# Where the stored part of y gets its scale, bias and maximum in the second pass

## The edit

GpSimd's scale and bias of a stored tile (L613) goes away, with its wait for the DMA. ScalarE does scale, bias and maximum of that tile in place, as the last instruction of the same piece of its own list. VectorE's addition of x no longer takes the maximum with zero.

```diff
--- before.py
+++ after.py
@@ -528,7 +528,7 @@
                 xk = xbuf[:, h, :, cols(k)]
                 dve.wait_ge(bn_spill_ready, CT * (NSP * j + spill + 1))
                 dve.wait_ge(x_in[h][k], 16 * (PAIRS + j + 1))
-                v.scalar_tensor_tensor(xk, y_sb[:, spill % YS], 0.0, xk, ALU.max, ALU.add).then_inc(added_spill, 1)
+                v.tensor_tensor(xk, y_sb[:, spill % YS], xk, ALU.add).then_inc(added_spill, 1)
 
             def pair2(j, first=False, last=False):
                 for l in range(U):
@@ -605,30 +605,15 @@
             pair(PAIRS - 1, last=True)
 
 
-            def bn_spilled(j, spill, ot, first):
-
-                slot = spill % YS
-                if first and spill == 0 and ot == 0:
-                    pool.wait_ge(bn_ready, 1)
-                p.tensor_scalar(y_sb[:, slot, ot, :], y_sb[:, slot, ot, :], bn_a[:, ot:ot + 1],
-                                bn_b[:, ot:ot + 1], ALU.mult, ALU.add).then_inc(bn_spill_ready, 1)
-
             def pair2(j, first=False, last=False):
                 for r in range(NF):
                     n = NF * j + r
                     pool.wait_ge(sum_hi2_ready, n + 1)
                     p.tensor_tensor(split[:, r % SPLITS, 1, CT:], x_sum2[:, r % 2], split[:, r % SPLITS, 0, CT:],
                                     ALU.subtract).then_inc(sum_lo2_ready, 1)
-                    for spill, l in enumerate(SPILLED):
-                        if r == FORMED.index(l - 1) + 1 - CT:
-                            pool.wait_ge(y_back[spill % YS], 16 * (YT * j + spill // YS + 1))
                     pool.wait_ge(lo2_ready, n + 1)
                     p.tensor_tensor(split[:, r % SPLITS, 1, CH:CT], g2[:, r % 2, CH:],
                                     split[:, r % SPLITS, 0, CH:CT], ALU.subtract).then_inc(lo3_ready, 1)
-                    for spill, l in enumerate(SPILLED):
-                        ot = r - (FORMED.index(l - 1) + 1 - CT)
-                        if 0 <= ot < CT:
-                            bn_spilled(j, spill, ot, first)
 
             pair2(0, first=True)
             with pool.Fori(1, PAIRS - 1) as j:
@@ -745,6 +730,17 @@
                     a.activation(ps, ps, ACT.Relu, bias=bn_b[:, ot:ot + 1],
                                  scale=bn_a[:, ot:ot + 1]).then_inc(relu_ready, 1)
 
+            def relu_spilled(j, r):
+
+                for spill, l in enumerate(SPILLED):
+                    ot = r - (FORMED.index(l - 1) + 1 - CT)
+                    if 0 <= ot < CT:
+                        if ot == 0:
+                            act.wait_ge(y_back[spill % YS], 16 * (YT * j + spill // YS + 1))
+                        yt = y_sb[:, spill % YS, ot, :]
+                        a.activation(yt, yt, ACT.Relu, bias=bn_b[:, ot:ot + 1],
+                                     scale=bn_a[:, ot:ot + 1]).then_inc(bn_spill_ready, 1)
+
             def pair2(j, first=False, last=False):
                 for r in range(NF):
                     before2, r_before2 = j + (r - 2) // NF, (r - 2) % NF
@@ -758,6 +754,11 @@
                     make_hi2(j, r)
                     if not (first and r < 2):
                         relu(before2, r_before2, 1)
+                    if first and r == 2:
+                        relu_spilled(j, 0)
+                        relu_spilled(j, 1)
+                    if not (first and r < 2):
+                        relu_spilled(j, r)
                     if first and r == 0:
                         act.wait_ge(bvar_ready, 1)
                         a.activation(b_std[:, :], b_var[:, :], ACT.Sqrt).then_inc(bstd_ready, 1)
```

## The computation

```python
kernel = conv[:, 0, 0][idx]                      # idx = arange(512)[None] + arange(512)[:, None]
out = jnp.einsum('bchw,oc->bohw', gn(x), kernel)
mean = jnp.mean(out, axis=(0, 2, 3), keepdims=True)
var = jnp.var(out, axis=(0, 2, 3), keepdims=True)
out = (out - mean) * jax.lax.rsqrt(var + EPS)
out = out * gamma[None, :, None, None] + beta[None, :, None, None]
return x + jax.nn.relu(out)
```

## Baseline

| what | value |
|---|---|
| median of 3 runs | 3050.41 us (3049.79 to 3059.65) |
| the profiled execution, time | 3058.74 us |
| the profiled execution, span | 3056.8 us |
| busy over the span: TensorE, VectorE, ScalarE, GpSimd | 2894.2, 2912.5, 2577.7, 2296.8 us |
| granted TensorE clock, mean | 0.995 |
| 2000 to 2500 us (second pass), VectorE busy | 495.92 us |

### Its profile

How to read it: one execution, slowest core, us unless ns; L and a number is a source line. 1 busy time by engine, 2 the same in 40 slices (tenths; PEclk the granted TensorE clock), 3 DMA queues, 4 the chain that set the end, 5 groups by cost and what they waited for, 6 DMA issues and landing times. The chain is left out here.

```text
span 3056.8 us, 51569 instructions
## 1 busy us (share of the span) xinstructions
PE 2894.2 (95%) x15239; PEld 1486.8 (49%) x15239; DVE 2912.5 (95%) x4578; ACT 2577.7 (84%) x3459; POOL 2296.8 (75%) x1188
## 2 busy tenths in 40 slices
PE   4999999999999999999998999999999999999998
PEld 2555555555555555555553444444444444444444
DVE  7999999999989999999958999999999999999998
ACT  4888888888888888888886888888888888888887
POOL 3988998998998999888994666665655666665665
PEclk9999999999999999999999999999999999999999
DMA  6444444444444444444444899889989888998895
GB/s 228 159 138 154 145 155 145 155 156 143 156 144 156 144 156 156 144 152 137 162 150 155 286 318 324 302 299 324 317 291 316 316 310 299 318 320 300 300 323 205
DMA packets 365564, 677.00 MB, mean 221 GB/s; under 512 B 12880, under 2 KB 357072, under 8 KB 365520
## 3 DMA queue, kind: packets, MB, share of 16 engines
q1 hardware_dynamic: 365520, 676.45, 65.3%
HBM read 441.52 MB, written 234.88 MB: 221 GB/s over the span
## 5 line engine op out<-in xcount | busy, mean ns | idle before, releaser
L801 PE MATMUL y_ps<-split,d_hi 128*128 128x448 f16 x3136 | 1109.6, 354 | 100.0 <-DVE y_ps L515 93.1
L802 PE MATMUL y_ps<-split,d_hi 128*128 128x448 f16 x3136 | 1108.8, 354 | 0.0
L803 PE MATMUL y_ps<-split,d_lo 128*128 128x448 f16 x3136 | 1108.5, 353 | 0.0
L626 POOL TENSOR_TENSOR split<-work,split 128x896 f16<-128x896 f32 x192 | 417.3, 2173 | 553.9 <-DVE split L507 553.9
L657 ACT ACTIVATE xbuf<-xbuf,coef 128x448 f32<-128x448 f32 x896 | 608.6, 753 | 0.0
L584 POOL TENSOR_TENSOR work<-xbuf 128x896 f32<-128x896 f32 x224 | 497.5, 2221 | 83.8 <-ACT xbuf L657 83.8
L598 POOL TENSOR_TENSOR split<-xbuf,split 128x896 f16<-128x896 f32 x224 | 526.1, 2349 | 0.0
L801 PE MATMUL y_ps<-split,w_hi 128*128 128x448 f16 x1472 | 520.1, 353 | 6.1 <-DVE y_stats L364 6.0
L364 DVE BATCH_NORM_STATS2 y_stats<-y_ps 128x6 f32<-128x448 f32 x896 | 516.2, 610 | 4.1 <-PE y_ps L803 4.1
L801 PEld LDWEIGHTS y_ps<-split,d_hi 128*128 128x128 f16 x3136 | 311.6, 99 | 427.2 <-DVE y_ps L515 141.1
L802 PE MATMUL y_ps<-split,w_hi 128*128 128x448 f16 x1472 | 519.3, 353 | 0.0
(11 more groups left out here) (89 smaller groups left out, 3636.7 us busy)
## 6 DMA issues: line engine op xcount, KB each, us to landing
xbuf<-x SPq DMA_DIRECT2D x448, 896.0 KB, 6.5
out<-xbuf SPq DMA_DIRECT2D x224, 896.0 KB, 5.1
y_scratch<-y_sb SPq DMA_DIRECT2D x32, 896.0 KB, 4.3
y_sb<-y_scratch SPq DMA_DIRECT2D x32, 896.0 KB, 6.7
work<-conv SPq DMA_DIRECT2D x1, 511.5 KB, 7.8
work<-conv SPq DMA_DIRECT2D x1, 448.0 KB, 8.4
gmats<-group_mats SPq DMA_DIRECT2D x1, 128.0 KB, 7.9
gam<-gamma SPq DMA_DIRECT2D x1, 2.0 KB, 7.8
```

The costliest lines, as they stand in the source:

```text
L626: p.tensor_tensor(split[:, r % SPLITS, 1, CH:CT], g2[:, r % 2, CH:], split[:, r % SPLITS, 0, CH:CT], ALU.subtract).then_inc(lo3_ready, 1)
L801: t.matmul(ps, w[0][:, tile], hi, start=(c == 0 and not add), stop=False, skip_group_check=add)
L802: t.matmul(ps, w[0][:, tile], lo, start=False, stop=False, skip_group_check=add)
L803: last = t.matmul(ps, w[1][:, tile], hi, start=False, stop=(c == CH - 1), skip_group_check=add)
```

## Measured

Faster: a run takes 2.6% less time than it did.

The changed kernel took 2971.12 us (median of 4 runs, 2969.92 to 2980.46) against 3053.27 us before (4 runs, the three of the table above and one more): 82 us less, a ratio of 0.9735 with a 95% interval of 0.9708 to 0.9763. The profiled execution after has a span of 2970.3 us; granted TensorE clock 0.996 against 0.995, so the clock plays no part.

The account below looks back on a forecast made before the run. The prediction took GpSimd's L613, holding VectorE, to bound the second pass, then ScalarE once changed: 86 us offered, shrunk to 35, plus about 10 from slack; 3050 less about 45 gives 3005 us, range 2980 to 3032.

Parts of the forecast that it names:

- GpSimd's instruction lies on the path by holding VectorE: Second pass: VectorE's scalings L491 are held until GpSimd's L620 ends, which starts only after L613; such a piece lasts 7.33 us.
- What removing it offers, 0.67 us in each of 128 pieces, 86 us: Second pass: without L613 a piece lasts 6.66 us instead of 7.33, offering 86 us over 8 pieces of each pair.
- ScalarE becomes the limit at 7.0 to 7.1 us a piece and leaves 35 us of the gain: In the 128 pieces, ScalarE's 6.3 us plus about 0.70 us for one more activation shrinks the gain to about 35 us.
- Some slack of ScalarE gives back another 10 us: In the four other pieces of a pair, slack that ScalarE regains should add about 10 us of gain.
- No gain from dropping the maximum in VectorE's addition: VectorE's addition of x moves the same number of elements without the maximum, so no gain was expected.
- The way to the slower side, where ScalarE's wait for GpSimd stays and 0.70 us comes on top of every piece: Wait before L724 stays, 0.70 us adds to all 128 pieces, giving about 3140 us; chance of slower 0.06.

## Review

### Why the prediction was right on the cause and wrong on the size

The second pass works in pieces (12 in each of 16 pairs of images), and in 8 of the 12, 128 in all, a tile of the stored y is scaled beside the piece's own work. The main cause of the measured gain, 3053.27 to 2971.12 us: GpSimd's scale and bias of a stored tile stood ahead of GpSimd's remainder of the sum, and VectorE's two scalings of x are held inside their instruction until that remainder is made. With the scale gone the two scalings take 1.38 us in place of 2.09 in such a piece, and a piece falls from 7.33 to 6.62 us. Shown by two runs: with an idle scale of the same shape put back on GpSimd at the old place, and all else as changed, the kernel took 3054.47 us, as much as before (3054.18); with the real scale moved behind the remainder, GpSimd doing as much as ever, it took 2993.17 us.

- **GpSimd's instruction lies on the path by holding VectorE: right.** In the pieces read from the kernel before, the changed one and the two kernels just named, the pair of scalings ends 0.66 to 0.67 us after GpSimd's remainder does, early or late.
  The Trainium skill, page "SBUF — State Buffer", section "Who interferes with whom", says that VectorE, in a mode that uses two ports (which a `tensor_scalar`, as these scalings are, can enter), and GpSimd share a pair of ports as an exclusive lock: whoever issues first has it for the whole instruction, and the other blocks fully. By that rule a scaling that runs into GpSimd's instruction must wait for its end, and the trace agrees: a single scaling takes 0.50 us at least and up to 1.74 us before, and up to 0.97 us after; with the scale moved, VectorE got through between GpSimd's two instructions, and GpSimd's scale took 1.12 us in place of 0.72.
- **What removing it offers, 0.67 us in each of 128 pieces, 86 us: right, if a little small.** Measured are 0.71 us a piece (7.33 less 6.62), 91 us in all; with nobody scaling the stored y the kernel took 2963.89 us, 90 us less than before.
- **ScalarE becomes the limit at 7.0 to 7.1 us a piece and leaves 35 us of the gain: wrong, this is the step that failed.** The sum was made of 6.3 us busy a piece plus 0.70 us for the new activation; measured is a piece of 6.81 to 6.82 us. Both terms rest on lengths from start to end, and on ScalarE an instruction starts before the one ahead of it has ended. The timeline of ScalarE in the changed kernel, one whole piece from one stored tile (L741) to the next (L718 and L723 are its casts to float16, L709 normalises x, L730 is scale, bias and maximum in PSUM):

```profile
2209.20 0.75 ACT L741 ACTIVATE y_sb<-y_sb,bn_b,bn_a 128x448 f32<-128x448 f32 x1
2209.85 0.93 ACT L718 CAST split<-work 128x896 f16<-128x896 f32 x1
2210.68 1.30 ACT L730 ACTIVATE y_ps<-y_ps,bn_b,bn_a 128x448 f32<-128x448 f32 x2
2211.91 1.41 ACT L709 ACTIVATE work<-xbuf,coef 128x448 f32<-128x448 f32 x2
2213.21 1.68 ACT L723 CAST split<-work 128x1792 f16<-128x1792 f32 x1
2214.78 1.31 ACT L730 ACTIVATE y_ps<-y_ps,bn_b,bn_a 128x448 f32<-128x448 f32 x2
2216.01 0.76 ACT L741 ACTIVATE y_sb<-y_sb,bn_b,bn_a 128x448 f32<-128x448 f32 x1
```

  From start to start the piece takes 6.81 us: the new activation 0.65 us (2209.20 to 2209.85, though it is 0.75 us long) and the rest 6.16 us. Before, ScalarE waited twice in such a piece, 0.81 us for GpSimd ahead of its half of x and 0.17 us for VectorE's sum (L502) ahead of the cast that is L718 above and was L733:

```profile
2226.14 0.94 ACT L733 CAST split<-work 128x896 f16<-128x896 f32 x1 [0.17 <-DVE work L502]
```

  The last 0.1 us of the instruction ahead of each wait counted as busy with nothing over it: 7.33 us less the two waits are 6.35 us busy, and less two such ends 6.15 us. So 6.3 was too much for a ScalarE that no longer waits. The check: with the activation done twice pieces took 7.48 us, which is 6.16 + 2 x 0.65 to within 0.02; the prediction's prices give 6.3 + 1.4 = 7.7.
  The Trainium skill, page "ScalarE: Activation LUTs", section "What ACT_TABLE_LOAD costs", says that back-to-back activations overlap by about 93 ns. The trace agrees: 0.75 us long, 0.65 us apart.
- **Some slack of ScalarE gives back another 10 us: right in kind, too small.** At 6.82 us ScalarE falls only 0.2 us behind VectorE's 6.62 in a piece, and in the half pair read above, with four stored tiles, it started with a wait of 0.36 us in hand. So three of its first five pieces kept 6.62 us and two took 6.83, where the prediction had four at 7.0 to 7.1. With 6.82 us in all 128 pieces the gain would have been (7.33 less 6.82) x 128 = 65 us, where the prediction had 35; the other 17 of the 82 us come mostly from pieces that stayed shorter than that, where it had 10. Against the kernel in which nobody scales, the new work cost 0.35 us a half pair, 11 us in all by the traces and 7 us between the two medians. The prediction had given it 41 (86 less 45).
- **No gain from dropping the maximum in VectorE's addition: right**, 2.017 us before and 2.018 us after.
- **The way to the slower side, where ScalarE's wait for GpSimd stays and 0.70 us comes on top of every piece: did not happen.** ScalarE's wait for GpSimd ahead of its half of x was 48.1 us in 500 before and is 13.2 us now: the new work went into it.

### What to carry to other kernels

Where GpSimd and VectorE work side by side, look for VectorE instructions whose length varies (here 0.50 to 1.74 us for one shape) and ask which GpSimd instruction ends just before they do: where VectorE sets the pace, that instruction, and what GpSimd does right ahead of it, is on the critical path, though no wait says so. Here the order on GpSimd mattered more than the work: moving the scale behind the other instruction brought 61 of the 82 us, without giving ScalarE anything to do. Before loading an engine that has waits, sum its work from start to start in a stretch without waits, since lengths and busy time hold tails that vanish once it is full; and stop when it is full, as here the second activation cost 88 us where the first cost 7 to 11.

### What the runs showed that was not expected

In these traces VectorE and GpSimd hold each other an instruction at a time. With GpSimd's scale queued right behind its remainder of the sum, VectorE's waiting scaling still went in between, GpSimd's scale then took 1.12 us in place of 0.72, and VectorE's next addition with both inputs in SBUF took 1.33 us in place of 1.09. So the same 0.7 us of GpSimd cost VectorE 0.24 us there, and 0.71 us ahead of the remainder. It goes the other way too: in the piece with the stored addition GpSimd's remainder, 1.89 us elsewhere, takes 3.60 us beside VectorE's addition of 2.02 us, before the change and after it.
